# Expert tiles: TensorE turns rows two tiles and gates one tile ahead; activated gate and inner rows in two buffers

## The chip, the core and the metric

The kernel runs on one core of one Trainium2 chip. The metric is the device time of one execution in microseconds (us); lower is better. The engines are TensorE (PE in the profile; PEld are its weight loads), VectorE (DVE), ScalarE (ACT), GpSimd (POOL) and SyncE (SP, which here only issues DMAs). Each works through its own queue in order and waits for the others on counting semaphores.

## What is computed

The reference is a tower of four blocks over 8 x 256 tokens with 256 features. Each block adds an attention-like layer and a feed-forward layer, each on layer-normed rows, to the running rows h. The change touches the two feed-forward layers that route every token to 2 of 8 experts. Cut to what matters:

```python
h = h + _L0_ffn_ref(_layernorm(h), ...)   # sigmoid router
    for e in range(8):
        m = (expert_ids == e)[:, None]
        hid = silu(routed @ w1[e].T) * (routed @ w3[e].T)
        out_r = out_r + where(m, hid @ w2[e].T, 0)
    shared = silu(xf @ sw1.T) * (xf @ sw3.T) @ sw2.T
...
h = h + _L1_ffn_ref(_layernorm(h), ...)   # softmax router
    for e in range(8):
        hid = where(se == e, gelu(xd @ w_in[e] + b_in[e]), 0)
        y = y + where(se == e, hid @ w_out[e] + b_out[e], 0)
```

All matrices are 256 x 256 in float32. A program on the host packs the weights of each expert into one matrix per partition.

## The kernel before

The function `tiled_experts` serves both layers. With `gated` true (the first layer, tensors named x0_) a tile needs a gate product, an up product and an output product; with `gated` false (the second layer, x1_) it needs one inner product with a bias and an output product with a bias. They are called the gated stage and the plain stage here. A router sorts the 4096 (token, expert) pairs by expert into N = 23 tiles of 256 rows, each of one expert. Where the profile writes "x_", it is x0_ or x1_.

One tile i goes through these steps (p = i % 2 throughout):

- GpSimd gathers its 256 rows into `xin[i % 4]` by two indirect DMAs (line 587), after `turned` says that tile i-4 has been read.
- SP loads the expert's weights into `wbuf[p]` in two DMAs: the inner part w1 and w3 (line 887), then w2 (line 890). In the plain stage a third one brings the output bias `bo[p]` (line 894). The first waits until tile i-2 has used its weights, the second for the output product of tile i-2, the third for VectorE's addition of tile i-2, since there are two buffers of each. These waits stand in one queue, so the first load of tile i+1 also stands behind the w2 load (and the bias load) of tile i:

```python
e = sp.value_load(sh.tile_expert[0:1, i:i + 1], min_val=0, max_val=E - 1)
...
    sp.wait_ge(u_ready if gated else h_ready, i - 1)
sp.dma_start(wbuf[p][:, 0:W2], matrices[:, 0:W2]).then_inc(w_in[p], 16)
...
    sp.wait_ge(o_ready, i - 1)
sp.dma_start(wbuf[p][:, W2:WCOLS], matrices[:, W2:WCOLS]).then_inc(w2_in[p], 16)
```

- Gated only: VectorE scales the rows by the slot's weight (line 1074), two tiles ahead.
- TensorE turns the tile (4 transposes of 128 x 128, line 107) into a PSUM bank, and ScalarE copies that to `xT[p]` (line 1022).
- TensorE forms the gate product (line 115; float32 matmuls appear twice in the trace, so 8 records) and, gated, the up product (8 more).
- Gated: ScalarE applies Silu into `sg` (line 1036), VectorE multiplies by the up product into `hT` (line 1092). Plain: ScalarE applies Gelu with the bias into `hT` (line 1041). `sg` and `hT` exist once.
- TensorE forms the output product (line 123, 8 records). VectorE copies it to `y[p]` (line 1099), or adds the bias (line 1101), and ScalarE's queue stores `y[p]` to HBM (line 1026), 256 KB.

The order on TensorE is written out by hand: for each i the gate (and up) product of tile i, the turn of tile i+1, the output product of tile i. The gated stage runs a shared expert over all 8 blocks of rows ahead of its tiles, with the same `sg` and `hT`.

Of the kernel before, what the change touches and what calls it, by code (L numbers as in the profile page):

```python
# [18 lines left out]
ALU = mybir.AluOpType  # L19
# [4 lines left out]
P = 128  # L24
D = 256
DC = D // P
B = 8
# [32 lines left out]
def bc(ap, shape):  # L60

    return ap.unsqueeze(1).broadcast_to(shape)
# [772 lines left out]
def tiled_experts(nc, sh, name, gate, kind, attn, rows, obuf, wts, bias=None, b_out=None):  # L835
# [5 lines left out]
    with ExitStack() as ctx, Signals(nc) as signals:  # L841
# [7 lines left out]
        bo = [sb(f"bo{p}", [P, D]) for p in range(2)] if not gated else None  # L849
        xin = [sb(f"xin{p}", [P, TB, D]) for p in range(NX)]  # L850
        xT = [sb(f"xT{p}", [P, DC, TILE]) for p in range(2)]
        sg, hT = sb("sg", [P, DC, TILE]), sb("hT", [P, DC, TILE])
        y = [sb(f"y{p}", [P, TB, D]) for p in range(2)]
        y_shared = sb("y_shared", [P, B, ST, D]) if gated else None

# [17 lines left out]
        with nc.Block() as block:  # L873
# [46 lines left out]
            def _(pe):  # L920
# [14 lines left out]
                def shared_out(b):  # L935
                    pe.wait_ge(h_s, b + 1)
                    if b >= 1:
                        pe.wait_ge(y_s, b)
                    for t in range(ST):
                        last = project_rows(pe, p_o[0][:, t, :], hT, w2[SHARED], t)  # L940
                    last.then_inc(o_s, 1)

                router.tensor_logits(pe)
# [24 lines left out]
                        pe.wait_ge(xT_ready, i - 1)  # L968
                    turn(pe, p_t[i % 2], xin[i % NX], sh.ident[:]).then_inc(turned, 1)

                turn_tile(0)
                for i in range(N):
                    p = i % 2
                    pe.wait_ge(xT_ready, i + 1)
                    pe.wait_ge(w_in[p], 16 * (i // 2 + 1))
                    if gated and i == 0:
                        pe.wait_ge(h_s, B)
                    if i >= 2:
                        pe.wait_ge(h_ready, i - 1)
                    for c in range(DC):  # L980
                        last = project(pe, p_g[p][:, c, :], w1[p], xT[p], c * P)
                    last.then_inc(g_ready, 1)
                    if gated:
                        for c in range(DC):
                            last = project(pe, p_u[p][:, c, :], w3[p], xT[p], c * P)
                        last.then_inc(u_ready, 1)
                    if i + 1 < N:
                        turn_tile(i + 1)
                    pe.wait_ge(h_ready, i + 1)
                    pe.wait_ge(w2_in[p], 16 * W2_DMAS * (i // 2 + 1))  # L990
                    if gated and i == 0:
                        pe.wait_ge(y_s, B)
                    if i >= 2:
                        pe.wait_ge(y_ready, i - 1)
                    for t in range(TB):
                        last = project_rows(pe, p_o[p][:, t, :], hT, w2[p], t)
                    last.then_inc(o_ready, 1)

            @block.scalar
            def _(a):  # L1000
                router.scalar_copies(a)
                router.scalar_soft(a)
                a.preload_act_table(ACT.Silu if gated else ACT.Gelu_apprx_tanh)
                if gated:
                    def shared_y(b):
                        a.wait_ge(o_s, b + 1)
                        a.copy(y_shared[:, b, :, :], p_o[0]).then_inc(y_s, 1)

                    for b in range(B):
                        a.wait_ge(g_s, b + 1)  # L1010
                        if b >= 1:
                            a.wait_ge(h_s, b)
                        a.activation(sg[:], p_g[0], ACT.Silu).then_inc(sg_s, 1)
                        if b >= 1:
                            shared_y(b - 1)
                    shared_y(B - 1)

                def copy_turned(i):
                    a.wait_ge(turned, i + 1)
                    if i >= 2:  # L1020
                        a.wait_ge(u_ready if gated else g_ready, i - 1)
                    a.copy(xT[i % 2][:], p_t[i % 2]).then_inc(xT_ready, 1)  # L1022

                def store(i):
                    a.wait_ge(y_ready, i + 1)
                    a.dma_start(obuf[i * TILE:(i + 1) * TILE, :].rearrange("(t p) d -> p t d", t=TB), y[i % 2][:]
                                ).then_inc(stored[i % 2], 16)

                copy_turned(0)
                for i in range(N):  # L1030
                    p = i % 2
                    a.wait_ge(g_ready, i + 1)
                    if gated:
                        if i >= 1:
                            a.wait_ge(h_ready, i)
                        a.activation(sg[:], p_g[p], ACT.Silu).then_inc(sg_ready, 1)
                    else:
                        if i >= 1:
                            a.wait_ge(o_ready, i)
                        for c in range(DC):  # L1040
                            last = a.activation(hT[:, c, :], p_g[p][:, c, :], ACT.Gelu_apprx_tanh,  # L1041
                                                bias=wbuf[p][:, W2 - DC + c:W2 - DC + c + 1])
                        last.then_inc(h_ready, 1)
                    if i + 1 < N:
                        copy_turned(i + 1)
                    if i >= 1:
                        store(i - 1)
                store(N - 1)
                for p in range(2):
                    a.wait_ge(stored[p], 16 * ((N + 1 - p) // 2))  # L1050
                a.preload_act_table(ACT.Exp)

            @block.vector
            def _(v):
                def shared_hidden(b):
                    v.wait_ge(sg_s, b + 1)
                    v.wait_ge(u_s, b + 1)
                    if b >= 1:
                        v.wait_ge(o_s, b)
                    v.tensor_tensor(hT[:], sg[:], p_u[0], ALU.mult).then_inc(h_s, 1)  # L1060

                def between(at):
                    if gated and at in SHARED_AT:
# [7 lines left out]
                def scale(i):  # L1071
# [3 lines left out]
                                               router.slot_weight[:, i * TB + t:i * TB + t + 1], None, ALU.mult)  # L1075
                    last.then_inc(scaled, 1)

                if gated:
                    for b in range(len(SHARED_AT), B):
                        shared_hidden(b)  # L1080
                    scale(0)
                    scale(1)
                for i in range(N):
                    p = i % 2
                    if gated:
                        v.wait_ge(sg_ready, i + 1)
                        v.wait_ge(u_ready, i + 1)
                        if i >= 1:
                            v.wait_ge(o_ready, i)
                        else:  # L1090
                            v.wait_ge(o_s, B)
                        v.tensor_tensor(hT[:], sg[:], p_u[p], ALU.mult).then_inc(h_ready, 1)
                        if i + 2 < N:
                            scale(i + 2)
                    v.wait_ge(o_ready, i + 1)
                    if i >= 2:
                        v.wait_ge(stored[p], 16 * (i // 2))
                    if gated:
                        v.tensor_copy(y[p][:], p_o[p]).then_inc(y_ready, 1)
                    else:  # L1100
                        v.tensor_tensor(y[p][:], p_o[p], bc(bo[p][:], [P, TB, D]), ALU.add).then_inc(y_ready, 1)  # L1101


H = 16
# [1920 lines left out]
```

## Time and profile before

| | us |
|---|---|
| median of 3 runs | 2000.37 (1998.18 to 2000.41) |
| the profiled execution, its own time | 1998.74 |
| its span in the trace | 1997.0 |
| gated stage, first gate product to the last tile's copy | 359.56 to 505.8 |
| plain stage, first gate product to the last tile's addition | 886.42 to 997.2 |
| TensorE busy over the span | 1593.1 (80%) |

A page of the profile gives the busy time of each engine, the groups of instructions and what released each after an idle time. The timeline lists instructions by start time; a row merges instructions of one kind that follow each other (x8 is eight of them, and the second number is the time that they cover). In brackets at its end stands how long the engine was idle before it and who ended that. PEld rows are the better ruler for TensorE, as they follow each other without overlap in these stages. SPq and ACTq rows are the issue of DMAs; the time from an issue to the landing of its data is listed apart. In both stages all 23 tiles look alike, one every 6.28 us in the gated stage and one every 4.65 us in the plain one.

### The profile page before, as it was taken

The page shows a single profiled execution, that of the slowest core. Times are in us where ns is not written, and L with a number is a line of the kernel's source. Part 1 is how long each engine was busy: PE and PEld are TensorE (multiplying, and loading weights), DVE is VectorE, ACT ScalarE, POOL GpSimd, SP SyncE. Part 2 cuts the span into 40 slices and gives each one's busy share as a digit, 9 for nine tenths or more (in the row PEclk, how much of TensorE's full clock was granted, in tenths as well). Part 3 has the DMA queues.
Part 4 walks back from the last instruction along what each step waited for, and adds up shares of the span by engine and source line. Part 5 has one row for each costly group of instructions (what it writes and reads, how often), then busy time and mean ns, then how long its engine had stood idle before and what let it go on. Part 6 is the DMA issues. An engine that isn't in the chain of part 4 may idle for free. (4 is left out here: it accounts for less than half of the span.)

```text
span 1997.0 us, 28016 instructions
## 1 busy us (share of the span) xinstructions
PE 1593.1 (80%) x9314; PEld 1247.0 (62%) x9316; DVE 1119.0 (56%) x3119; ACT 740.0 (37%) x2060; POOL 390.2 (20%) x508
## 2 busy tenths in 40 slices
PE   2888978999699787748859898499999867888375
PEld 1777847777588455437648687277878655555232
DVE  4777746232476677641136654533333277888686
ACT  0222321111111699512213243134232136899243
POOL 3000012431531000123264000221000081010000
PEclk8999988999899899969969899699999989999688
DMA  4000021566110000138711000423222140000001
GB/s 126 1 0 0 0 89 47 156 208 187 53 32 11 1 2 2 57 91 253 210 56 33 1 1 15 159 74 114 88 73 69 33 133 9 1 2 2 0 0 42
DMA packets 72351, 121.45 MB, mean 61 GB/s; under 512 B 16800, under 2 KB 46624, under 8 KB 70176
## 3 DMA queue, kind: packets, MB, share of 16 engines
q1 hardware_dynamic: 39296, 64.25, 10.6%
q0 software_dynamic: 11712, 32.00, 5.8%
q10 hardware_dynamic: 21216, 23.60, 3.3%
q8 instruction: 68, 1.11, 0.2%
q14 instruction: 59, 0.48, 0.1%
HBM read 94.12 MB, written 25.69 MB: 60 GB/s over the span
## 5 line engine op out<-in xcount | busy, mean ns | idle before, releaser
L2674 PE MATMUL x_bank<-x_xT,x_wf 128*128 128x320 f32 x512 | 140.7, 436 | 1.4 <-ACT x_xT L2696 1.4
L2685 PE MATMUL x_bank<-x_wp,x_hT 128*128 128x256 f32 x640 | 140.3, 380 | 1.1 <-DVE x_hT L2737 1.1
L123 PE MATMUL x_bank<-x_w,x_hT 128*128 128x256 f32 x432 | 109.8, 397 | 30.7 <-ACT x_hT L1041 11.3
L2685 PEld LDWEIGHTS x_bank<-x_wp,x_hT 128*128 128x128 f32 x640 | 121.0, 190 | 19.0 <-DVE x_hT L2737 3.0
L2038 ACT ACTIVATE a_pr<-a_pr,a_negmax 128x256 f32<-128x256 f32 x256 | 127.1, 502 | 8.4 <-POOL a_negmax L1883 5.1
L115 PE MATMUL x_bank<-x_xT,x_w 128*128 128x256 f32 x552 | 128.7, 383 | 1.4 <-ACT x_xT L1022 1.4
L2674 PEld LDWEIGHTS x_bank<-x_xT,x_wf 128*128 128x128 f32 x512 | 98.1, 192 | 42.0 <-ACT x_xT L2696 1.8
L2711 ACT ACTIVATE x_r<-x_bank 128x320 f32<-128x320 f32 x128 | 55.9, 437 | 174.2 <-PE x_bank L2674 174.2
L115 PEld LDWEIGHTS x_bank<-x_xT,x_w 128*128 128x128 f32 x552 | 105.7, 192 | 16.9 <-ACT x_xT L1022 2.0
L2737 DVE TENSOR_TENSOR x_hT<-x_r 128x320 f32<-128x320 f32 x128 | 63.0, 492 | 94.7 <-ACT x_r L2711 94.7
L2450 ACT ACTIVATE a_pr<-a_pr,a_negmax 128x128 f32<-128x128 f32 (+1 forms) x256 | 113.4, 449 | 5.5 <-DVEq L2543 2.3
L123 PEld LDWEIGHTS x_bank<-x_w,x_hT 128*128 128x128 f32 x432 | 79.6, 193 | 52.7 <-ACT x_hT L1041 17.1
L2121 DVE CUSTOM_DVE_ANT_0 a_pr<-a_bank,masks 128x256 f32<-128x256 f32 x256 | 93.2, 420 | 14.3 <-PE a_bank L1937 8.1
L100 POOL TENSOR_TENSOR a_rstd<-a_mv,minus_half 128x2 f32<-128x2 f32 x48 | 36.5, 761 | 291.7 <-DVE a_mv L355 208.6
L1950 PE MATMUL a_bank<-ident,a_pr 128*128 128x128 f32 x512 | 72.3, 286 | 21.9 <-ACT a_prT L2054 21.9
L2364 PE MATMUL a_bank<-ident,a_pr 128*128 128x128 f32 x384 | 58.3, 289 | 32.3 <-ACT a_prT L2466 32.3
L2541 DVE CUSTOM_DVE_ANT_0 a_pr<-a_bank,a_mask 128x128 f32<-128x128 f32 (+1 forms) x256 | 76.2, 354 | 13.9 <-PE a_bank L2352 8.8
L1950 PEld LDWEIGHTS a_bank<-ident,a_pr 128*128 128x128 f32 x512 | 56.5, 143 | 39.7 <-ACT a_prT L2054 29.5
L2743 DVE COPY x_y<-x_bank 128x256 f32<-128x256 f32 x40 | 17.0, 424 | 105.2 <-PE x_bank L2685 105.2
L1101 DVE TENSOR_TENSOR x_y<-x_bank,x_bo 128x512 f32<-128x512 f32 x23 | 15.9, 691 | 102.7 <-PE x_bank L123 102.7
L587 POOL DMA_INDIRECT x_xin<-normed_rows,x2r_source x40 | 38.6, 964 | 172.0 <-PE x_bank L2658 133.2
L2364 PEld LDWEIGHTS a_bank<-ident,a_pr 128*128 128x128 f32 x384 | 42.2, 143 | 46.9 <-ACT a_prT L2466 40.1
(598 smaller groups left out, 3609.9 us busy)
## 6 DMA issues: line engine op xcount, KB each, us to landing
x_w<-L_ffn_experts SPq DMA_DIRECT2D x23, 512.0 KB, 4.1
x_w<-L_ffn_experts SPq DMA_DIRECT2D x46, 256.0 KB, 3.4
slot_results<-x_y ACTq DMA_DIRECT2D x46, 256.0 KB, 4.5
x_wf<-L_ffn_c_fc SPq DMA_DIRECT2D x8, 1024.0 KB, 6.2
x_wp<-L_ffn_c_proj SPq DMA_DIRECT2D x8, 1024.0 KB, 4.8
x_w<-L_ffn_experts SPq DMA_DIRECT2D x23, 257.0 KB, 4.0
slot_results<-x_y ACTq DMA_DIRECT2D x8, 640.0 KB, 6.3
x_bo<-L_ffn_b_out SPq DMA_DIRECT2D x23, 128.0 KB, 3.4
```

What stands on the lines that cost most here:

```text
L115: last = pe.matmul(out, w[:, c, m0:m0 + m], xT[:, c, :], start=(c == 0), stop=(c == chunks - 1))
L123: last = pe.matmul(out, xT[:, c, t * P:(t + 1) * P], w[:, c, :], start=(c == 0), stop=(c == chunks - 1))
L1950: last = pe.transpose(p_t[r % 2][:, kb * S + t * P:kb * S + (t + 1) * P], pr[n % 2][:, r, t, kb * P:(kb + 1) * P], sh.ident[:])
L2038: a.activation(pr[n % 2][:, r, t, :], pr[n % 2][:, r, t, :], ACT.Exp, bias=negmax[n % 2][:, r, t:t + 1], accum_out=rsum[b % 2][:, t, h:h + 1])
L2121: v.tensor_tensor_reduce(pr[n % 2][:, r, t, :], p_s[r][:, t, :], masks[:, h, t, :], 1.0, NEG, ALU.mult, ALU.max, accum_out=most[n % 2][:, ...
L2364: last = pe.transpose(p_t[r % 2][:, at:at + P], pr[n % 2][:, r, src:src + P], sh.ident[:])
L2450: a.activation(pr[n % 2][:, r, cols], pr[n % 2][:, r, cols], ACT.Exp, scale=-1.0, bias=negmax[n % 2][:, r, t:t + 1], accum_out=rsum[b % 2] ...
L2541: v.tensor_tensor_reduce(pr[n % 2][:, r, cols], p_s[r][:, cols], mask[:, cols], -float(LAT) ** -0.5, -NEG, ALU.add, ALU.min, accum_out=neg ...
L2674: last = pe.matmul(p_g[n % GB], wf[p][:, c, f * P:(f + 1) * P], xT[p][:, c, half * HALF:(half + 1) * HALF], start=(c == 0), stop=(c == DC ...
L2685: last = pe.matmul(p_o[t % 2], hT[:, f, t * P:(t + 1) * P], wp[p][:, f, :], start=(f == 0), stop=(f == FC - 1))
L2711: a.activation(r[n % GB][:], p_g[n % GB], ACT.Relu).then_inc(relu_ready, 1)
L2737: v.tensor_tensor(hT[:, f, half * HALF:(half + 1) * HALF], r[n % GB][:], r[n % GB][:], ALU.mult).then_inc(h_ready, 1)
```

## The change

TensorE's order becomes: turns of tiles 0 and 1, gate (and up) of tile 0, and then for each i the turn of tile i+2, the gate (and up) of tile i+1, the output product of tile i. ScalarE and VectorE are put in an order that fits: ScalarE copies the turned tile i+2, activates tile i+1 and stores tile i-1; VectorE scales tile i+3, multiplies tile i+1 and evicts tile i. `sg` and `hT` become pairs, so each waits for the output product two tiles back, and no longer one. SP's and GpSimd's code, the weight buffers, the bias buffers, `xin`, `xT`, `y` and the PSUM banks are as they were. The shared expert uses the first buffer of each pair.

```diff
-        sg, hT = sb("sg", [P, DC, TILE]), sb("hT", [P, DC, TILE])
+        sg, hT = ([sb(f"{n}{p}", [P, DC, TILE]) for p in range(2)] for n in ("sg", "hT"))
...
-                turn_tile(0)
-                for i in range(N):
+                def gate_up(i):
...
-                    if i + 1 < N:
-                        turn_tile(i + 1)
+
+                def rows_out(i):
+                    p = i % 2
...
-                        last = project_rows(pe, p_o[p][:, t, :], hT, w2[p], t)
+                        last = project_rows(pe, p_o[p][:, t, :], hT[p], w2[p], t)
                     last.then_inc(o_ready, 1)
+
+                turn_tile(0)
+                turn_tile(1)
+                gate_up(0)
+                for i in range(N):
+                    if i + 2 < N:
+                        turn_tile(i + 2)
+                    if i + 1 < N:
+                        gate_up(i + 1)
+                    rows_out(i)
...
-                        if i >= 1:
-                            a.wait_ge(h_ready, i)
-                        a.activation(sg[:], p_g[p], ACT.Silu).then_inc(sg_ready, 1)
+                        if i >= 2:
+                            a.wait_ge(h_ready, i - 1)
+                        a.activation(sg[p][:], p_g[p], ACT.Silu).then_inc(sg_ready, 1)
                     else:
-                        if i >= 1:
-                            a.wait_ge(o_ready, i)
+                        if i >= 2:
+                            a.wait_ge(o_ready, i - 1)
...
+                copy_turned(0)
+                copy_turned(1)
+                hidden(0)
+                for i in range(N):
+                    if i + 2 < N:
+                        copy_turned(i + 2)
                     if i + 1 < N:
-                        copy_turned(i + 1)
+                        hidden(i + 1)
                     if i >= 1:
                         store(i - 1)
...
+                def product(i):
+                    p = i % 2
+                    v.wait_ge(sg_ready, i + 1)
+                    v.wait_ge(u_ready, i + 1)
+                    if i >= 2:
+                        v.wait_ge(o_ready, i - 1)
+                    elif i == 0:
+                        v.wait_ge(o_s, B)
+                    v.tensor_tensor(hT[p][:], sg[p][:], p_u[p], ALU.mult).then_inc(h_ready, 1)
...
-                    scale(0)
-                    scale(1)
+                    for i in range(3):
+                        scale(i)
+                    product(0)
...
-                        if i + 2 < N:
-                            scale(i + 2)
+                        if i + 3 < N:
+                            scale(i + 3)
+                        if i + 1 < N:
+                            product(i + 1)
```

How this moves the instructions, first TensorE in the gated stage, tiles 1 to 3 (banks 0 and 1 hold turned rows, 2 and 3 the gate, 4 and 5 the up product, 6 and 7 the output). Before:

```order
L115 MATMUL x0_bank3<-x0_xT1,x0_w1 128x256 x4
L115 MATMUL x0_bank5<-x0_xT1,x0_w1 128x256 x4
L107 MATMUL x0_bank0<-ident,x0_xin2 128x128 x4
L123 MATMUL x0_bank7<-x0_w1,x0_hT 128x256 x4
L115 MATMUL x0_bank2<-x0_xT0,x0_w0 128x256 x4
L115 MATMUL x0_bank4<-x0_xT0,x0_w0 128x256 x4
L107 MATMUL x0_bank1<-ident,x0_xin3 128x128 x4
L123 MATMUL x0_bank6<-x0_w0,x0_hT 128x256 x4
L115 MATMUL x0_bank3<-x0_xT1,x0_w1 128x256 x4
```

After:

```order
L115 MATMUL x0_bank3<-x0_xT1,x0_w1 128x256 x4
L115 MATMUL x0_bank5<-x0_xT1,x0_w1 128x256 x4
L123 MATMUL x0_bank6<-x0_w0,x0_hT0 128x256 x4
L107 MATMUL x0_bank1<-ident,x0_xin3 128x128 x4
L115 MATMUL x0_bank2<-x0_xT0,x0_w0 128x256 x4
L115 MATMUL x0_bank4<-x0_xT0,x0_w0 128x256 x4
L123 MATMUL x0_bank7<-x0_w1,x0_hT1 128x256 x4
L107 MATMUL x0_bank0<-ident,x0_xin0 128x128 x4
L115 MATMUL x0_bank3<-x0_xT1,x0_w1 128x256 x4
```

The output product of a tile (L123) now stands behind the turn and the gate and up products of the tile after it, and the turned rows are those of two tiles on.

TensorE in the plain stage, from the output product of tile 0 before and the turn of tile 2 after. Before:

```order
L123 MATMUL x1_bank6<-x1_w0,x1_hT 128x256 x4
L115 MATMUL x1_bank3<-x1_xT1,x1_w1 128x256 x4
L107 MATMUL x1_bank0<-ident,x1_xin2 128x128 x4
L123 MATMUL x1_bank7<-x1_w1,x1_hT 128x256 x4
L115 MATMUL x1_bank2<-x1_xT0,x1_w0 128x256 x4
L107 MATMUL x1_bank1<-ident,x1_xin3 128x128 x4
L123 MATMUL x1_bank6<-x1_w0,x1_hT 128x256 x4
```

After:

```order
L107 MATMUL x1_bank0<-ident,x1_xin2 128x128 x4
L115 MATMUL x1_bank3<-x1_xT1,x1_w1 128x256 x4
L123 MATMUL x1_bank6<-x1_w0,x1_hT0 128x256 x4
L107 MATMUL x1_bank1<-ident,x1_xin3 128x128 x4
L115 MATMUL x1_bank2<-x1_xT0,x1_w0 128x256 x4
L123 MATMUL x1_bank7<-x1_w1,x1_hT1 128x256 x4
L107 MATMUL x1_bank0<-ident,x1_xin0 128x128 x4
```

Here the one gate product of the next tile stands between a turn and an output product.

ScalarE in the middle of the plain stage (L1041 and L1050 are the Gelu, L1022 and L1032 the copy of turned rows, L1026 and L1036 the store). Before:

```order
L1041 ACTIVATE x1_hT<-x1_bank3,x1_w1 128x256 x2
L1022 COPY x1_xT0<-x1_bank0 128x512
L1026 DMA slot_results<-x1_y0 128x2x256
L1041 ACTIVATE x1_hT<-x1_bank2,x1_w0 128x256 x2
L1022 COPY x1_xT1<-x1_bank1 128x512
L1026 DMA slot_results<-x1_y1 128x2x256
```

After:

```order
L1036 DMA slot_results<-x1_y0 128x2x256
L1032 COPY x1_xT0<-x1_bank0 128x512
L1050 ACTIVATE x1_hT1<-x1_bank3,x1_w1 128x256 x2
L1036 DMA slot_results<-x1_y1 128x2x256
L1032 COPY x1_xT1<-x1_bank1 128x512
L1050 ACTIVATE x1_hT0<-x1_bank2,x1_w0 128x256 x2
```

The store of a tile now follows the Gelu of the tile two on, where it followed the Gelu of the tile one on.

## Rows read from the trace of the kernel before

**Rows 1.** Windows, mid gated stage: us; busy (count) by engine, PEclk, DMA, GB/s.
```profile
434.00:459.00 25.00, 23.41 (x113) 19.81 (x112) 7.49 (x17) 4.73 (x8) 7.42 (x9) 1.00 0.70 209
```

**Rows 2.** Timeline, gated stage: start, us, engine line op, tiles, [idle before <-releaser].
```profile
428.94 3.43 PEld L115 LDWEIGHTS x_bank<-x_xT,x_w 128*128 128x128 f32 x16
...
432.40 0.57 PEld L107 LDWEIGHTS x_bank<-ident,x_xin 128*128 128x128 f32 x4
...
433.61 1.59 PEld L123 LDWEIGHTS x_bank<-x_w,x_hT 128*128 128x128 f32 x8 [0.64 <-DVE x_hT L1092]
...
435.23 3.43 PEld L115 LDWEIGHTS x_bank<-x_xT,x_w 128*128 128x128 f32 x16
...
435.64 0.69 DVE L1099 COPY x_y<-x_bank 128x512 f32<-128x512 f32 x1 [1.56 <-PE x_bank L123]
435.77 0.33 SPq L890 DMA_DIRECT2D x_w<-L_ffn_experts  x1
```

**Rows 3.** Windows, mid plain stage.
```profile
930.00:953.00 23.00, 20.54 (x100) 17.01 (x100) 3.45 (x5) 6.56 (x15) 9.38 (x10) 1.00 0.88 255
```

**Rows 4.** Timeline, plain stage.
```profile
940.00 1.70 PEld L115 LDWEIGHTS x_bank<-x_xT,x_w 128*128 128x128 f32 x8
...
941.72 0.58 PEld L107 LDWEIGHTS x_bank<-ident,x_xin 128*128 128x128 f32 x4
...
943.02 1.60 PEld L123 LDWEIGHTS x_bank<-x_w,x_hT 128*128 128x128 f32 x8 [0.73 <-ACT x_hT L1041]
...
943.14 0.34 SPq L887 DMA_DIRECT2D x_w<-L_ffn_experts  x1
...
944.65 1.70 PEld L115 LDWEIGHTS x_bank<-x_xT,x_w 128*128 128x128 f32 x8
...
945.06 0.69 DVE L1101 TENSOR_TENSOR x_y<-x_bank,x_bo 128x512 f32<-128x512 f32 x1 [3.96 <-PE x_bank L123]
...
945.92 0.33 SPq L894 DMA_DIRECT2D x_bo<-L_ffn_b_out  x1
```

**Rows 5.** Timeline, start of the gated stage: SP queue, then TensorE's first gates.
```profile
340.43 0.36 SPq L890 DMA_DIRECT2D x_w<-L_ffn_experts  x1
...
341.56 0.34 SPq L887 DMA_DIRECT2D x_w<-L_ffn_experts  x1
...
359.56 3.32 PEld L115 LDWEIGHTS x_bank<-x_xT,x_w 128*128 128x128 f32 x16 [0.96 <-ACT x_xT L1022]
```

**Rows 6.** Timeline, start of the plain stage.
```profile
880.27 0.34 SPq L894 DMA_DIRECT2D x_bo<-L_ffn_b_out  x1
...
881.38 0.34 SPq L887 DMA_DIRECT2D x_w<-L_ffn_experts  x1
...
886.42 3.06 PEld L115 LDWEIGHTS x_bank<-x_xT,x_w 128*128 128x128 f32 x8 [1.07 <-ACT x_xT L1022]
...
891.25 0.34 SPq L887 DMA_DIRECT2D x_w<-L_ffn_experts  x1
```

**Rows 7.** Line L887 in the gated stage, 345 to 500: landing of its loads.
```profile
DMA to landing us min/median/max: 3.6/4.1/5.2
```

**Rows 8.** Line L887 in the plain stage, 890 to 990: landing of its loads.
```profile
DMA to landing us min/median/max: 3.1/4.1/6.4
```

**Rows 9.** Line L887 in 881 to 882: the one load issued there.
```profile
DMA to landing us min/median/max: 3.7/3.7/3.7
```

**Rows 10.** Line L887 in 341.3 to 341.8: the one load issued there.
```profile
DMA to landing us min/median/max: 6.2/6.2/6.2
```

**Rows 11.** Line L587 in 883 to 883.5: tile 1's second gather, plain stage.
```profile
L587 POOL DMA_INDIRECT x_xin<-normed_rows,x1r_source x1: 946/946/946, 883.2 to 883.2; - x1
...
DMA to landing us min/median/max: 3.9/3.9/3.9
```

**Rows 12.** Timeline, end of the gated stage: the last tile's copy.
```profile
505.13 0.69 DVE L1099 COPY x_y<-x_bank 128x512 f32<-128x512 f32 x1 [2.09 <-PE x_bank L123]
```

**Rows 13.** Timeline, end of the plain stage.
```profile
996.47 0.69 DVE L1101 TENSOR_TENSOR x_y<-x_bank,x_bo 128x512 f32<-128x512 f32 x1 [3.96 <-PE x_bank L123]
```

More of the change, by code:

```diff
@@ L939, in shared_out @@
                     for t in range(ST):
-                        last = project_rows(pe, p_o[0][:, t, :], hT, w2[SHARED], t)
+                        last = project_rows(pe, p_o[0][:, t, :], hT[0], w2[SHARED], t)
                     last.then_inc(o_s, 1)
@@ L1012, in _ @@
                             a.wait_ge(h_s, b)
-                        a.activation(sg[:], p_g[0], ACT.Silu).then_inc(sg_s, 1)
+                        a.activation(sg[0][:], p_g[0], ACT.Silu).then_inc(sg_s, 1)
                         if b >= 1:
@@ L1027, in store, with hidden @@
                                 ).then_inc(stored[i % 2], 16)
-                copy_turned(0)
-                for i in range(N):
+                def hidden(i):
                     p = i % 2
@@ L1033, in _ @@
                     if gated:
-                        if i >= 1:
-                            a.wait_ge(h_ready, i)
-                        a.activation(sg[:], p_g[p], ACT.Silu).then_inc(sg_ready, 1)
-                    else:
-                        if i >= 1:
-                            a.wait_ge(o_ready, i)
+                        if i >= 2:
+                            a.wait_ge(h_ready, i - 1)
+                        a.activation(sg[p][:], p_g[p], ACT.Silu).then_inc(sg_ready, 1)
+                    else:
+                        if i >= 2:
+                            a.wait_ge(o_ready, i - 1)
                         for c in range(DC):
-                            last = a.activation(hT[:, c, :], p_g[p][:, c, :], ACT.Gelu_apprx_tanh,
+                            last = a.activation(hT[p][:, c, :], p_g[p][:, c, :], ACT.Gelu_apprx_tanh,
                                                 bias=wbuf[p][:, W2 - DC + c:W2 - DC + c + 1])
                         last.then_inc(h_ready, 1)
+                copy_turned(0)
[4 more added lines that the diff above has]
+                        copy_turned(i + 2)
                     if i + 1 < N:
-                        copy_turned(i + 1)
+                        hidden(i + 1)
                     if i >= 1:
@@ L1059, in shared_hidden @@
                         v.wait_ge(o_s, b)
-                    v.tensor_tensor(hT[:], sg[:], p_u[0], ALU.mult).then_inc(h_s, 1)
+                    v.tensor_tensor(hT[0][:], sg[0][:], p_u[0], ALU.mult).then_inc(h_s, 1)
                 def between(at):
@@ L1085, in _ @@
                     if gated:
[L1086 to L1092, printed above, removed]
-                        if i + 2 < N:
-                            scale(i + 2)
+                        if i + 3 < N:
+                            scale(i + 3)
+                        if i + 1 < N:
+                            product(i + 1)
                     v.wait_ge(o_ready, i + 1)
```

## The prediction

> **What bounds the kernel now.** Only two stretches of the span change, the gated stage and the plain stage, 23 tiles each. I read for each first the windows in its middle, then the timeline of one tile, then the landing times of the weight loads.
>
> In the windows TensorE is busy 23.41 of 25 us in the gated stage and 20.54 of 23 us in the plain one, at a granted clock of 1.00, while VectorE and ScalarE are busy under a third of the time; the DMA engines' share is 0.70 and 0.88 [rows 1, 3]. So TensorE sets the pace, the DMA system is not far behind, and in the plain stage it is close. The timeline of a gated tile shows where TensorE stands: the weight loads of the output product start 0.64 us late, behind VectorE's product, and that product began only when the up product had ended [rows 2]. In the plain stage the same place costs 0.73 us, behind ScalarE's Gelu [rows 4]. These are the waits that the new order covers: with the gate of the next tile ahead of the output product, the Silu, the product or the Gelu (a chain of about 1 us) have 1.7 us (plain) or 3.4 us (gated) of TensorE work over them. The tile pitch is 435.23 - 428.94 = 6.29 us gated [rows 2] and 944.65 - 940.00 = 4.65 us plain [rows 4].
>
> **Part 1, TensorE's own work per tile.** Eight loads without a wait take 1.70 us [rows 4]; the 1.59 us of the output product in the gated stage are these eight with the first one partly hidden in the wait. A gated tile without the wait is 3.43 + 0.57 + 1.70 us plus three seams of 0.02, together 5.76 us [rows 2, 4]: 0.53 us less than now. A plain tile is 1.70 + 0.58 + 1.70 + 0.06 = 4.04 us [rows 4]: 0.61 less than now. If nothing else came up, that is 23 x 0.53 + 23 x 0.61 = 26 us.
>
> **Part 2, the wait that comes in its place.** The weight buffers stay two, and SP's order stays as it is, but TensorE now needs the inner weights of tile j earlier against the events that let SP fetch them. In SP's queue the inner load of tile j stands behind the w2 load of tile j-1, which waits for the output product of tile j-3, and in the plain stage also behind the bias load of tile j-1, which waits for VectorE's addition of tile j-3. Before, the gate of tile j came behind the output product of tile j-1; now it comes ahead of it. So a loop closes over two tiles: addition of tile j-3, bias load of j-1, inner load of j, its landing, gate of j, output product of j-1, addition of j-1.
>
> Plain, from start to start of the addition: 0.86 us to the bias load's issue [rows 4]; 1.11 us on to the next inner load's issue where nothing holds it (it reads the expert's number from SBUF first) [rows 6]; L us to the landing; 1.72 us for the gate; 2.04 us from the first weight load of the output product to the addition's start (945.06 - 943.02) [rows 4]. The sum is 5.73 + L for two tiles. It equals the present 9.30 at L = 3.57, and TensorE's own 8.08 at L = 2.35. L is not known in the new order. In the stage as it runs it is 3.1 at least, 4.1 in the median and 6.4 at most [rows 8]. At the stage's start there is one load in just the new position, 1.11 us behind a bias load, while gathers run: it took 3.7 us [rows 6, 9], but there was no store to HBM beside it. I take the median, 4.1, since all the bytes of a tile, which now keep the engines busy 0.88 of the time [rows 3], have to move in any case. The pitch is then (5.73 + 4.1) / 2 = 4.92 us, 0.27 more than now: the 0.73 us wait for the Gelu turns into one of about 0.9 us for weights.
>
> Gated, the same loop without the bias: 0.13 us from the copy's start to the w2 load [rows 2], 1.13 to the inner load [rows 5], L, 3.45 for gate and up, 2.03 to the copy. That is 6.74 + L, against 11.52 of TensorE's own work: the loads stay hidden up to L = 4.78. The stage's landings are 3.6 to 5.2 us, median 4.1 [rows 7], with a load twice as large. A w2 load of 256 KB now runs just ahead of it, so it may take some tenths more; at the start, amid the loads of two tiles and the gathers, one took 6.2 us [rows 5, 10], which I leave as the outer bound. I take 5.80 us as the mean pitch, 0.04 over TensorE's own, for the tiles whose load is late.
>
> A rule of the Trainium skill speaks to L. By DMA: Bandwidth & Descriptors, section Anatomy of one DMA, a transfer takes about 2.0 us plus its bytes over 436 GB/s; that would make an estimated 2.6 us of the plain stage's 257 KB, where the rows show 4.1. With 2.6 the plain loop would be 8.33 us and the stage would gain; it is the rule for a transfer that is alone.
>
> **Part 3, starts and ends.** Gated: the gate of tile 0 starts at 359.56 as now [rows 5], since the turn of tile 1 fits into the wait for the first copy. Then come gate and up (3.45), the turn of tile 2 (0.59), gate and up of tile 1 (3.45) and the output product; the first copy to y starts at 369.1. Twenty-one pitches of 5.80 and, at the end, the last output product directly behind the one before it (1.73) put the last copy at 492.6. It is at 505.13 now [rows 12]: **-12.5 us**. With 5.76 it would be -13.4, with L at 5.2 throughout (pitch 5.97) -9.0.
>
> Plain: the turn of tile 1 now stands ahead of the gate of tile 0 and needs tile 1's second gather, issued at 883.2 and landed 3.9 later, at 887.1 [rows 11]. So the gate of tile 0 starts at about 888.0 where it started at 886.42 [rows 6]: 1.6 us lost. The inner load of tile 2, issued at 891.25 once the first Gelu was done [rows 6], goes to 892.85, lands at 896.95, and the addition of tile 1 follows at 896.95 + 1.72 + 2.04 = 900.7. Ten loops of 9.83 bring tile 21 to 999.0, and tile 22 follows 1.72 later. I take 1 us off for the last loads, which no gathers accompany any more. That is 999.7 against 996.47 [rows 13]: **+3.2 us**.
>
> **Part 4, what costs nothing.** The turns two tiles ahead need rows gathered 4 tiles back: about three pitches of time over a landing of 3.9 us [rows 11]. Scaling three tiles ahead (0.6 us of an idle VectorE) delays nobody: the product queued behind it has a whole output product of cover. The store goes out behind the Gelu two tiles on instead of one; `y[p]` is wanted again some 5.4 us after that issue in the plain stage if no load is late, and 7 if one is. That covers an ordinary store but little more; should the stores be late, VectorE's addition, the bias load and the inner load queue behind them, and this adds to the same wait. Outside the two stages nothing moves.
>
> **The sum.** -12.5 + 3.2 = -9.3 us on the profiled execution's own 1998.74, which makes 1989.4; this execution lies 1.6 under the median of the runs, so I say 1990.
>
> **The rivals.** *Short landings, both stages gain.* The inner load comes after w2 and bias loads in its queue and the store has gone by then; the 3.7 us at the start [rows 9] speak for it, the share of 0.88 against it [rows 3]. With L = 3.1, the stage's least, the plain pitch is 4.42, the first loop starts 1 us earlier and the last addition comes at about 989.7: -6.8; with -13.4 gated that is -20.2, so 1979. The time at the estimate of 2.6 us (the rule of the Trainium skill named above) would be 1973. *Late loads eat the gain, no change.* At L = 5.0 the plain stage loses 13.2 (pitch 5.37) and the gated one gains 10.8: +2.4, so 2001. *Late loads, slower.* One mechanism, the landing of the inner load behind the burst of w2, bias and gathers that the same output product sets off; it decides from L of about 5.1 in both stages. At 5.6 the plain pitch is 5.67, +19.7, the gated pitch 6.17, -4.6, together +15, so 2014. Rows for it: the longest landings, 6.4 and 6.2 [rows 8, 10]; against it, the median of 4.1. *It doesn't do what it says*: the order of instructions shows that it does, and the only thing left would be a wait that I have overlooked.
>
> **How the numbers follow.** Forecast (L plain 3.6 to 4.6): 0.58, 1984 to 1996. Short landings: 0.27, of it 0.05 for 2.6 us. No change: 0.09. Slower: 0.05; overlooked 0.01. A measurement of this kernel tells a change of about 0.2%, 4 us, from none. Of the forecast's case a hundredth comes out too small, so faster 0.84, same 0.11, slower 0.05. The range runs from the short landings at 3.1 to the edge of the case of no change, 1979 to 1999.
>
> **What would show it.** Gated: pitch 5.76 to 5.85, no wait of L123 for VectorE, at most a few waits of L115 for a weight load. Plain: L123 waits no more for the Gelu, L115 waits for DMA of its weights, 0.8 to 1 us in most tiles; SP's inner load is issued about 1.1 us behind the bias load; pitch 4.8 to 5.0, with the first addition about 3 us later than before. I am wrong if the plain pitch is near 4.1 (the loop isn't closed by the loads), if the gated pitch stays over 6 (loads late there as well), or if turns or copies wait.

## The result, and the profile after

The changed kernel is slower by 0.3%: 2006.2 us in the median of 20 runs (1999.6 to 2018.1) against 2000.2 of the kernel before in 20 runs (1995.2 to 2002.6), a ratio of 1.0032 with a 95% interval from 1.0021 to 1.0043. The forecast was 1990, in a range from 1979 to 1999. The profiled execution of the changed kernel, 2008.7 us, lies 2.5 over its median; e10 below is a second one.

| us | before | after |
|---|---|---|
| median | 2000.2 | 2006.2 |
| gated stage, first gate load to the start of the last copy | 145.57 | 138.62 |
| gated pitch, copy of tile 0 to copy of tile 21, by 21 | 6.28 | 6.07 |
| plain stage, first gather to the start of the last addition | 117.14 | 135.61 |
| plain pitch, likewise | 4.66 | 5.56 |

The stages are measured from their own beginnings, as the work ahead of them shifts by a microsecond or two from run to run. The gated stage gained 7.0 us and the plain stage lost 18.5 us in the profiled execution, whose span grew by 10.0. The head of its page:

```profile
span 2007.0 us, 28016 instructions
...
PE 1589.0 (79%) x9316; PEld 1248.9 (62%) x9316; DVE 1119.5 (56%) x3119; ACT 742.5 (37%) x2060; POOL 391.6 (20%) x508
```

**Gated stage.** The timeline, tiles in the middle of the stage (start, us, engine, line, and in brackets the idle time ahead of it), answers to [rows 2]:

```profile
422.69 3.32 PEld L115 LDWEIGHTS x_bank<-x_xT,x_w 128*128 128x128 f32 x16 [1.94 <-issue]
...
426.03 1.70 PEld L123 LDWEIGHTS x_bank<-x_w,x_hT 128*128 128x128 f32 x8
...
428.17 0.69 DVE L1121 COPY x_y<-x_bank 128x512 f32<-128x512 f32 x1 [0.98 <-PE x_bank L123]
...
428.31 0.33 SPq L890 DMA_DIRECT2D x_w<-L_ffn_experts  x1
...
429.40 0.34 SPq L887 DMA_DIRECT2D x_w<-L_ffn_experts  x1
...
434.51 3.32 PEld L115 LDWEIGHTS x_bank<-x_xT,x_w 128*128 128x128 f32 x16 [0.56 <-issue]
```

L887 is the inner load, L890 the w2 load, L115 gate and up, L123 the output product, L1121 the copy. The output product waits for nobody now: 426.03 is 3.34 after the gate began at 422.69, without a gap. In its place the gate waits: the one at 434.51 uses the load issued at 429.40, which landed 5.1 us later. Of the gates of tiles 2 to 22, 15 start 0.06 us after their load has landed. The w2 load went out 0.14 us after the copy began, the inner load 1.09 after that. This is the loop of the prediction. In the window TensorE's weight loads take 19.91 of 25 us, where they took 19.81 [rows 1]; had the tiles come closer together, it would be more:

```profile
434.00:459.00 25.00, 23.61 (x114) 19.91 (x112) 8.08 (x17) 4.81 (x9) 7.58 (x8) 1.00 0.78 210
```

And the landing of the inner loads, over the whole stage, answers to [rows 7]:

```profile
DMA to landing us min/median/max: 3.6/5.1/6.6
```

The median is 5.1 us where it was 4.1; the mean of the 21 loads is 5.2.

**Plain stage.** Timeline of five tiles, answers to [rows 4]:

```profile
947.27 0.69 DVE L1123 TENSOR_TENSOR x_y<-x_bank,x_bo 128x512 f32<-128x512 f32 x1 [8.19 <-PE x_bank L123]
...
948.13 0.33 SPq L894 DMA_DIRECT2D x_bo<-L_ffn_b_out  x1
...
949.23 0.34 SPq L887 DMA_DIRECT2D x_w<-L_ffn_experts  x1
...
951.17 0.69 DVE L1123 TENSOR_TENSOR x_y<-x_bank,x_bo 128x512 f32<-128x512 f32 x1 [3.21 <-PE x_bank L123]
...
953.10 1.59 PEld L115 LDWEIGHTS x_bank<-x_xT,x_w 128*128 128x128 f32 x8 [1.77 <-ACT x_xT L1032]
953.13 0.34 SPq L887 DMA_DIRECT2D x_w<-L_ffn_experts  x1
...
956.87 0.69 DVE L1123 TENSOR_TENSOR x_y<-x_bank,x_bo 128x512 f32<-128x512 f32 x1 [5.00 <-PE x_bank L123]
...
958.82 1.59 PEld L115 LDWEIGHTS x_bank<-x_xT,x_w 128*128 128x128 f32 x8 [1.79 <-ACT x_xT L1032]
...
958.86 0.34 SPq L887 DMA_DIRECT2D x_w<-L_ffn_experts  x1
...
962.58 0.69 DVE L1123 TENSOR_TENSOR x_y<-x_bank,x_bo 128x512 f32<-128x512 f32 x1 [5.02 <-PE x_bank L123]
...
964.53 0.34 SPq L887 DMA_DIRECT2D x_w<-L_ffn_experts  x1
965.49 2.96 PEld L115 LDWEIGHTS x_bank<-x_xT,x_w 128*128 128x128 f32 x8 [2.75 <-issue]
...
968.54 1.96 PEld L123 LDWEIGHTS x_bank<-x_w,x_hT 128*128 128x128 f32 x8
...
970.94 0.69 DVE L1123 TENSOR_TENSOR x_y<-x_bank,x_bo 128x512 f32<-128x512 f32 x1 [7.67 <-PE x_bank L123]
971.07 1.60 PEld L115 LDWEIGHTS x_bank<-x_xT,x_w 128*128 128x128 f32 x8
```

L1123 is the addition, L894 the bias load. Follow one loop: the addition starts at 947.27, the bias load goes out 0.86 later, the inner load 1.10 after that (949.23), it lands after 3.8, the gate starts at 953.10, and the addition after next at 956.87: 9.60 us for two tiles, where 5.73 + 3.8 makes 9.53. The trace blames ScalarE's copy for the gate's wait, but that copy had ended at 952.2; the landing, 0.06 us ahead of the gate, is what fits, and 15 of these 21 gates start so in the plain stage too. Fourteen gates wait, 27.1 us in all, where the 22 output products waited 16.6 us for the Gelu before. The loop from 951.17 has a load that takes 5.6 us (953.13 to the gate at 958.82) and ends at 962.58, after 11.41; the one from 956.87 has one of 6.6 us (958.86 to 965.49) and ends at 970.94, after 14.07. That is more than 5.73 + 6.6: the gate takes 2.96 us in place of 1.60 and the output product 1.96 in place of 1.71. And the gate at 971.07 had its weights at about 969.9 (issued at 964.53, landed 5.4 later), but stood behind the slow pair in TensorE's queue.

The windows of the stage (us; busy time of PE, PEld, DVE, ACT, POOL; granted clock; DMA share; GB/s), where the clock was 1.00 before [rows 3]:

```profile
907.00:930.00 23.00, 18.65 (x93) 15.59 (x91) 3.46 (x5) 7.13 (x15) 8.72 (x10) 1.00 0.81 240
930.00:953.00 23.00, 17.87 (x80) 14.92 (x80) 2.77 (x4) 5.70 (x12) 7.36 (x8) 0.93 0.72 203
953.00:976.00 23.00, 17.98 (x80) 14.92 (x80) 2.77 (x4) 5.71 (x12) 6.63 (x7) 0.93 0.79 196
```

The granted clock is 0.93 in two of three windows. Where it falls to the lower of its two levels, 1.2 GHz, eight loads take about 3.0 us in place of 1.6. Two more such places in the same timeline (in the second it is the output product that slows down):

```profile
941.94 3.06 PEld L115 LDWEIGHTS x_bank<-x_xT,x_w 128*128 128x128 f32 x8 [3.39 <-issue]
...
977.93 1.78 PEld L115 LDWEIGHTS x_bank<-x_xT,x_w 128*128 128x128 f32 x8 [2.93 <-issue]
...
979.79 3.14 PEld L123 LDWEIGHTS x_bank<-x_w,x_hT 128*128 128x128 f32 x8
```

There are five in the stage (gates at 894.41, 941.94, 965.49, 977.93 and 998.98), each behind an idle time of TensorE of 2.4 to 3.4 us. Not every such idle time has one: in e8, below, a gate behind 3.30 us runs at full speed. The landing over the stage, answering to [rows 8]:

```profile
DMA to landing us min/median/max: 3.0/4.1/6.6
```

Its median is 4.1 as before, the mean of the 21 loads 4.34. The start of the stage (L107 is the turn) went as forecast; the first gate came 9.1 us after the first gather, where it was 7.1 before:

```profile
876.64 0.72 PEld L107 LDWEIGHTS x_bank<-ident,x_xin 128*128 128x128 f32 x4 [8.01 <-DMA x_xin<-normed_rows,x1r_source]
...
878.92 0.72 PEld L107 LDWEIGHTS x_bank<-ident,x_xin 128*128 128x128 f32 x4 [1.56 <-DMA x_xin<-normed_rows,x1r_source]
```

### The profile page after: what moved, and what is told of

Same layout as the page of the kernel before. It is cut to its first block and busy times, and to the rows that moved or that the text cites. A ratio compares the mean times of both kernels' runs of the same rounds, so it can differ in the third digit from the quotient of the medians.

```text
span 2007.0 us, 28016 instructions
## 1 busy us (share of the span) xinstructions
PE 1589.0 (79%) x9316; PEld 1248.9 (62%) x9316; DVE 1119.5 (56%) x3119; ACT 742.5 (37%) x2060; POOL 391.6 (20%) x508
## 5 line engine op out<-in xcount | busy, mean ns | idle before, releaser
L115 PE MATMUL x_bank<-x_xT,x_w 128*128 128x256 f32 x552 | 137.0, 400 | 30.9 <-issue 20.1
L115 PEld LDWEIGHTS x_bank<-x_xT,x_w 128*128 128x128 f32 x552 | 106.1, 199 | 51.0 <-issue 24.7
L123 PE MATMUL x_bank<-x_w,x_hT 128*128 128x256 f32 x432 | 105.9, 390 | 9.1 <-DVE x_hT L1076 9.1
L123 PEld LDWEIGHTS x_bank<-x_w,x_hT 128*128 128x128 f32 x432 | 84.7, 197 | 22.8 <-DVE x_hT L1076 10.3
L1123 DVE TENSOR_TENSOR x_y<-x_bank,x_bo 128x512 f32<-128x512 f32 x23 | 15.9, 692 | 121.2 <-PE x_bank L123 121.2
L1974 PEld LDWEIGHTS a_bank<-ident,a_pr 128*128 128x128 f32 x512 | 56.5, 143 | 39.8 <-ACT a_prT L2078 29.6
L1032 ACT COPY x_xT<-x_bank 128x512 f32<-128x512 f32 x46 | 26.9, 587 | 127.1 <-PE x_bank L107 127.1
L587 POOL DMA_INDIRECT x_xin<-normed_rows,x2r_source x40 | 38.7, 967 | 172.1 <-PE x_bank L2682 133.3
```

Of the source, the lines that this page charges most:

```text
L115: last = pe.matmul(out, w[:, c, m0:m0 + m], xT[:, c, :], start=(c == 0), stop=(c == chunks - 1))
L123: last = pe.matmul(out, xT[:, c, t * P:(t + 1) * P], w[:, c, :], start=(c == 0), stop=(c == chunks - 1))
L1974: last = pe.transpose(p_t[r % 2][:, kb * S + t * P:kb * S + (t + 1) * P], pr[n % 2][:, r, t, kb * P:(kb + 1) * P], sh.ident[:])
```

## The experiments

Twelve runs: nine other kernels, two of them twice, and the changed kernel once more. Theory A is the loop through SP's queue; the rivals are late landings whatever the order (B), TensorE's clock (C) and an action of the stages on each other (D). A pitch or a landing of a run is from its one profiled execution.

**e1, SP's order turned.** The changed kernel, and in SP's queue:

```diff
+                inner(0)            # inner(i): value_load, wait for h_ready or u_ready, inner load
+                for i in range(N):
+                    if i + 1 < N:
+                        inner(i + 1)
+                    outer(i)        # outer(i): wait for o_ready, w2 load; plain: wait for y_ready, bias load
```

> The changed kernel with one thing moved: SP issues the inner weight load of tile i+1 ahead of the w2 load (and bias load) of tile i, so an inner load no longer stands behind a wait for an output product. Theory A (the loop through SP's queue sets the pitch): the inner load of tile j then waits only for the hidden rows of tile j-2, so the plain loop is about 2.8 us + landing for two tiles, under TensorE's own 8.1; pitch 5.76 to 5.85 gated (6.07 in the changed kernel) and 4.1 to 4.5 plain (5.4), no wait of over 2 us on a gate product; time 1975 to 1986. Theory B (the loads are late because the traffic is too dense, whatever the order they are issued in): pitches stay near 6.0 and 5.3, time 2003 to 2010. Theory C (TensorE's clock is what costs): the granted clock stays at 0.93 in the plain stage even with the loads early, time over 2000.

Measured: 1974.3 us, ratio to before 0.987 (0.986 to 0.989). The gated stage takes 128.7 us at a pitch of 5.60, the plain one 110.0 at 4.41. Timeline of the gated stage (L889 is now the inner load, L896 the w2 load):

```profile
430.33 3.32 PEld L115 LDWEIGHTS x_bank<-x_xT,x_w 128*128 128x128 f32 x16
430.33 0.33 SPq L896 DMA_DIRECT2D x_w<-L_ffn_experts  x1
...
433.68 1.70 PEld L123 LDWEIGHTS x_bank<-x_w,x_hT 128*128 128x128 f32 x8
...
434.23 0.34 SPq L889 DMA_DIRECT2D x_w<-L_ffn_experts  x1
...
435.95 0.33 SPq L896 DMA_DIRECT2D x_w<-L_ffn_experts  x1
```

Gate and up, output product and turn follow without a gap. The inner load (434.23) goes out 3.9 us behind a w2 load and 1.7 ahead of the next. The windows, gated and early plain:

```profile
434.00:459.00 25.00, 25.00 (x128) 22.02 (x127) 9.18 (x19) 5.00 (x9) 7.55 (x8) 1.00 0.83 221
890.00:907.00 17.00, 17.00 (x88) 14.94 (x88) 2.77 (x4) 5.82 (x13) 8.41 (x10) 1.00 0.97 305
```

and the landing of the gated inner loads:

```profile
DMA to landing us min/median/max: 3.3/4.2/5.9
```

Theory A holds and B falls: with more traffic (221 and 305 GB/s against 210 and 229) nobody waits in these windows. The gated landing is 4.2 us again. What the changed kernel has and e1 has not is a w2 load issued 1.1 us ahead, and also gathers and a store right beside the inner load (428.85, 430.10 and 430.35 around 429.40). The kernel before tells these apart: it has the gathers and the store beside the load, the w2 load 3.5 us ahead, and a median landing of 4.1 us [rows 7]. Its timeline:

```profile
432.95 0.34 SPq L887 DMA_DIRECT2D x_w<-L_ffn_experts  x1
...
433.25 0.37 ACTq L1026 DMA_DIRECT2D slot_results<-x_y  x1
...
433.49 0.94 POOL L587 DMA_INDIRECT x_xin<-normed_rows,x0r_source  x1 [4.09 <-PE x_bank L107]
```

So the extra 1.0 us goes with the w2 load close ahead. Whether it counts that it is in the same queue, or only that its bytes move at the same time, no run separates. The plain stage of e1 still has eight waits, 10.5 us in all and one of them over 2 us on a gate, against the expectation; five of the eight lie behind 920, after a stretch in which the DMA engines are nearly full (share 0.95 to 0.97 from 890 to 930). That this fullness causes them was not tested. The granted clock over e1's plain stage is 0.96, so theory C alone does not hold either.

**e2 and e12, the same move in the kernel before.**

> The kernel before with the same move in SP's queue and nothing else. Theory A: in the old order of TensorE the inner loads come some 6 us ahead of their use and nobody waits for them, so the time stays within 0.2% of before, 1996 to 2004. If issuing the inner load earlier is worth something by itself (theory B2: the SP order is a gain of its own), it is faster by 4 us or more.

Measured: 2012.2 us, ratio 1.0062 (1.0047 to 1.0076): slower, against the expectation. e12 is the same kernel, run for its trace:

> e2 once more for a trace, since the profile of e2 was a disturbed one. Theory A' (formed on e2's time, 12 us over before): in the old order of TensorE the w2 load of tile i now stands behind the inner load of tile i+1, which waits for tile i-1's up product or Gelu, and so goes out about a gate and a Gelu later; the output product (L123 of the old order) then waits for its w2 or bias in the plain stage, and the gate products wait for nobody. Theory B2: waits for gate weights. Time 2008 to 2014.

2010.5 us in one run. The gated stage is as before (145.57), the plain one takes 129.8 at a pitch of 5.27. L889, L896 and L900 are inner, w2 and bias load:

```profile
941.57 0.33 SPq L896 DMA_DIRECT2D x_w<-L_ffn_experts  x1
...
942.09 0.33 SPq L900 DMA_DIRECT2D x_bo<-L_ffn_b_out  x1
...
948.43 1.60 PEld L123 LDWEIGHTS x_bank<-x_w,x_hT 128*128 128x128 f32 x8 [2.52 <-issue]
```

The bias issued at 942.09 landed after

```profile
DMA to landing us min/median/max: 6.3/6.3/6.3
```

us, that is at 948.4, and the output product at 948.43 waited for it (0.73 us before [rows 4], 2.52 here). It is the stage's longest landing of a bias (median 4.1), but the pattern is general: 17 of the 22 output products behind the first start 0.06 to 0.10 us after their bias has landed, and their waits sum to 28.0 us in place of 16.6. In the kernel before, those biases lay ready 1.4 us ahead or more. Theory A' holds: a bias load queued behind an inner load that itself waits for a Gelu goes out later. SP's order has to follow TensorE's: over the whole kernel either change alone costs time, both together gain.

**e3 and e4, one stage at a time.** `tiled_experts` of before for the other stage.

> The new order in the gated stage alone; the plain stage runs the old function. Theory A: -7 us (the gated stage of the changed kernel took 138.6 us from first gate to last copy against 145.6 before), so about 1993. If the two stages act on each other (theory D: say through the clock or through what is stored), the parts do not add up to the +6 of the whole with e4.

> The new order in the plain stage alone; the gated stage runs the old function. Theory A: +12 to +18 us (the plain stage of the changed kernel took 135.6 us from its first gather to its last addition against 117.1), so 2012 to 2018, with TensorE's gate products waiting for weights and the granted clock under 1.00 in the stage. Theory D as in e3.

e3: 1992.7 us, 0.9963 (0.9950 to 0.9975), gated stage 139.4 at a pitch of 6.11, inner loads in 5.2 us. e4: 2011.8 us, 1.0070 (1.0056 to 1.0084), plain stage 128.3 at 5.22. The medians are 6.5 under and 12.6 over the 1999.2 of before on that chip and add up to +6.1, where the whole gave +6.0. With intervals of 2.5 to 2.8 us to either side on each of the two, an action of the stages on each other of a few us could hide, but none is needed: theory D is not supported. One of the plain stage's windows in e4:

```profile
953.00:976.00 23.00, 18.59 (x84) 15.66 (x85) 2.77 (x4) 5.64 (x12) 6.59 (x8) 0.93 0.89 207
```

**e5 and e6, three weight buffers, bias buffers three or two.**

```diff
-                        sp.wait_ge(u_ready if gated else h_ready, i - 1)    # if i >= 2
+                        sp.wait_ge(u_ready if gated else h_ready, i - 2)    # if i >= 3; o_ready alike
...
-                            sp.wait_ge(y_ready, i - 1)
+                            sp.wait_ge(y_ready, i - 2)                      # e5 only
```

> The changed kernel with three weight buffers and three bias buffers in turn, SP's order as it was (inner, w2, bias, tile by tile); each wait of SP then looks three tiles back. Theory A: the loop spans three tiles, (5.7 + 4.3) / 3 = 3.3 us plain and (6.7 + 5.1) / 3 = 3.9 us gated, both under TensorE's work, so the waits for weights go: pitch near 5.6 gated and 3.9 to 4.5 plain, time 1972 to 1984. Theory B (loads late whatever their issue time): time over 2000.

> Three weight buffers, but the bias buffers left at two, so that in the plain stage SP still waits for the addition two tiles back before it goes on to the next inner load, whose buffer is long free. Theory A (the place in SP's queue, not the room in the buffers): the gated stage gains as in e5, the plain stage stays in the loop of 5.73 us + landing with a pitch of 4.9 to 5.5; time 1990 to 2001, 12 us or more over e5. Theory A2 (too few weight buffers is what counts): as e5, 1972 to 1984.

e5: 1971.2 us, 0.9858 (0.9844 to 0.9873), pitches 5.60 and 4.19. e6: 1997.2 us, 0.9982 (0.9973 to 0.9991), pitches 5.60 and 5.50. In e5 the gated inner loads land as late as in the changed kernel:

```profile
DMA to landing us min/median/max: 3.6/5.3/7.1
```

and no gate of that stage waits for them, since they are issued a tile earlier. In e6 the weights have room and the plain stage is as slow as in the changed kernel (L1126 addition, L895 bias load, L888 inner load):

```profile
902.67 0.69 DVE L1126 TENSOR_TENSOR x_y<-x_bank,x_bo 128x512 f32<-128x512 f32 x1 [3.71 <-PE x_bank L123]
...
903.53 0.33 SPq L895 DMA_DIRECT2D x_bo<-L_ffn_b_out  x1
...
904.63 0.34 SPq L888 DMA_DIRECT2D x_w<-L_ffn_experts  x1
```

The bias load goes 0.86 us behind the addition and the inner load 1.1 behind that, as in the loop. So for the inner load it is the place in the queue behind the wait for the addition that counts, and not the room in its own buffers: theory A2 falls. A third bias buffer, which moves that wait a tile back, is what e5 has more.

**e7, no bias loads.**

> The changed kernel without the bias loads of the plain stage after the first two tiles (later tiles add the first two tiles' bias rows, so this part of the work is left out). The inner load of the next tile then stands behind the w2 load alone: 5.0 us + landing for two tiles in place of 5.73, and 128 KB less traffic a tile. Theory A: plain pitch 4.4 to 4.8 (5.6 in the changed kernel's trace, 5.2 in e4), time 1985 to 1996. If the wait for the addition is not part of the loop: no change from 2006 beyond the missing traffic, 2002 or more.

1994.0 us, 0.9973 (0.9963 to 0.9982). The plain pitch is 4.81, just over the expectation, in a profiled execution (2003.4 us) that is the slowest of the eleven; the loop, 5.0 + 4.2 (the mean landing), makes 4.6. The bias load and the wait ahead of it are part of the loop. This kernel leaves out 128 KB a tile as well, but the mean landing hardly moved (4.2 against 4.3), so less traffic is not what shortens the loop.

**e8, e10, e11, the clock.**

```diff
+                    if not gated:
+                        turn(pe, p_t[i % 2], xin[i % NX], sh.ident[:])
                     turn(pe, p_t[i % 2], xin[i % NX], sh.ident[:]).then_inc(turned, 1)
```

> The changed kernel; in the plain stage TensorE turns each tile twice into the same bank (0.57 us more work a tile, the same result), which falls into its wait for weights. Theory C (part of the loss is the clock, which falls in the long waits, so that a gate and an output product take 3.0 in place of 1.7 us): the granted clock of the plain stage rises from 0.93 towards 1.00 and the time falls by 2 to 8 us from the 2006 of the changed kernel. Theory A alone (the loop, at any clock): no change or up to 4 us more.

> The changed kernel itself once more, beside e11 on the same chip, as the measure for it: 2004 to 2008.

> e8 once more (the plain stage turns each tile twice), beside the changed kernel on the same chip, since the 2.7 us between them were within the two intervals. Theory C (the clock is part of the loss): faster than e10 by 2 us or more, granted clock of the plain stage 0.98 to 1.00 against 0.92 to 0.95. Otherwise equal to e10 or slower by up to 3 us.

e8: 2003.5 us, 1.0025 (1.0011 to 1.0039). e10: 2007.5, 1.0038 (1.0024 to 1.0051). e11: 2003.8, 1.0025 (1.0012 to 1.0037). A window of e8's plain stage:

```profile
930.00:953.00 23.00, 20.50 (x113) 17.88 (x113) 3.24 (x5) 6.53 (x14) 8.49 (x9) 1.00 0.78 225
```

and the one gate of e8 behind a long idle time:

```profile
962.04 1.59 PEld L115 LDWEIGHTS x_bank<-x_xT,x_w 128*128 128x128 f32 x8 [3.30 <-issue]
```

The clock is 1.00 throughout e8's four windows of the stage. In e11 it is 0.93 in two of them, where two gates at 3.06 us remain, and 0.97 over the stage against 0.96 in e10: less than the 0.98 that was expected. With 13 us more of TensorE work (23 x 0.57) the kernel is not slower, and by the medians 3.7 us faster than e10 on the same chip. The means of all runs (26 of the changed kernel, 24 with the fill) differ by 2.2 us with an interval from -0.1 to 4.6. So the times favour theory C and don't settle it. The traces say more. Take for each the mean landing L, (5.73 + L) / 2, and add what gates and output products took beyond 1.6 and 1.7 us where the clock was low, spread over 21 pitches:

| plain stage, us | after | e10 | e4 | e11 | e8 |
|---|---|---|---|---|---|
| mean landing of 21 loads | 4.34 | 4.40 | 4.23 | 4.17 | 4.23 |
| loop, (5.73 + L) / 2 | 5.03 | 5.07 | 4.98 | 4.95 | 4.98 |
| low clock, a tile | 0.37 | 0.22 | 0.14 | 0.14 | 0 |
| sum | 5.40 | 5.29 | 5.12 | 5.09 | 4.98 |
| pitch measured | 5.56 | 5.35 | 5.22 | 5.20 | 5.07 |

The pitches follow the sum with 0.06 to 0.16 left over each time.

**e9, the two remedies together.**

> Three weight and bias buffers (e5) and SP's inner load ahead of w2 and bias (e1), together. Theory A: with either of the two the loop is already open, the gated stage has no wait left (pitch 5.60 in e1 and e5) and the plain stage is near what the DMA engines carry (share 0.86 in both), so the two together give nothing that adds up: 1968 to 1974, within 0.3% of e5. If the landing time still matters, the plain pitch of 4.19 in e5 falls to about 4.0 and the time to 1966 or less.

1970.0 us, 0.9851 (0.9837 to 0.9865), 1.3 under e5, which ran on another chip, and the two intervals overlap. The plain pitch is 4.06:

```profile
900.00:920.00 20.00, 20.00 (x104) 17.59 (x103) 3.46 (x5) 7.12 (x15) 9.66 (x11) 1.00 0.95 299
```

In this window (900 to 920) the DMA engines are busy 0.95 at 299 GB/s, and TensorE has no gap. e5 and e9 are the fastest versions, 1.4 to 1.5% under the kernel before; e1 gets nearly there without another buffer.

## Why the prediction was wrong

- **What bounds the kernel, and part 1** were right in kind. The waits for VectorE's product and the Gelu are gone, and TensorE's own gated tile is 5.60 us in e1, e5, e6 and e9, where I had 5.76. Where no weights are late the gain is there: 145.6 to 128.7 us in the gated stage.
- **Part 2, the mechanism**, was right for the loop: addition, bias load, inner load, landing, gate and output product are what the trace shows, term by term (0.86, 1.10, L, then 3.8), and e1, e5, e6 and e7 open it or leave it as they should. Its sizes were not, and it had no term for the clock; these are the two steps that failed.
- **Part 2, gated, the size of L** failed. I took "some tenths more" than 4.1, with 5.80 us as the pitch; with the w2 load 1.1 us ahead the median is 1.0 more (5.1 to 5.4 in the eight traces with that order, 4.1 to 4.2 in the five without it). (6.74 + 5.2) / 2 is 5.97, and 6.07 was measured: -7.0 us in place of -12.5. The last 0.10 stays open. The row that I had left as an outer bound, 6.2 [rows 10], pointed there.
- **Part 2, plain, the step from L to the pitch** failed, and it is the larger error: a pitch of 4.92 forecast, 5.56 in the profiled execution (5.35 in e10, 5.22 in e4), and +18.5 us in place of +3.2. Three things, in the profiled execution: the mean counts and not the median, 4.34 against 4.1, which makes 5.03; the clock: in the five places named above gates and output products took longer than their 1.6 and 1.7 us, by about 7.8 us together, 0.37 a tile; and 0.16 a tile are left. At 971.07 above, a late load of one loop held up the gate of the other in TensorE's in-order queue by 1.2 us; that this makes up the 0.16 is not shown. I had put the loop's constant parts at the full clock, with nothing for what a longer wait does to it, although the stage's start showed a gate of 3.06 us behind an idle time [rows 6]. The waits came out longer than said, too: 0.8 to 1 us in most tiles forecast, 1.9 in the mean of the fourteen measured.
- **Part 3** was right at the start of the plain stage (2.0 us against 1.6). The 1 us taken off for the last loads can't be made out among the waits.
- **The rivals.** The nearest one was on the page, late loads in both stages, slower from L of about 5.1; I gave it 0.05, by the median landing of the old order. The gated stage did have that landing. In the plain stage a mean of 4.3 was enough, because the clock and the queue made the loop dearer than 5.73 + L. The rule of the Trainium skill (DMA: Bandwidth & Descriptors, Anatomy of one DMA: 2.0 us plus bytes over 436 GB/s), an estimated 2.6 us for 257 KB, would have led further away: the shortest of the stage's 21 loads took 3.0, the median 4.1. That section states the rule for DMAs issued by GpSimd; the weight loads here are issued by SP.

## What to carry to other kernels

When TensorE's order is moved ahead, move the queue that fetches its weights in the same way: a load whose buffer is free still waits for whatever wait stands ahead of it in that queue. Write the loop down from the buffer's last use back to its next, price the landing at the place in the burst that it will have then (not where it has it now), take the mean, and add to a long wait on TensorE the slower clock that may follow it, here about 1.5 us a time. A third buffer for all that the queue waits on opens the loop as well; a third for a part of it does not.

## What the runs showed of the hardware that I had not expected

- A load of 512 KB issued 1.1 us behind one of 256 KB in the same queue landed in 5.1 to 5.4 us (medians of eight traces); with that load 3.1 us or more ahead in mid-stage, in 4.1 to 4.2 (five traces), at the same or higher traffic (e1: 221 GB/s).
- After five idle times of 2.4 to 3.4 us in the changed kernel the granted clock was at the lower level for some microseconds, so that eight loads took 3.0 in place of 1.6 us. After others it was not: in e8 after 3.30 us, in e4 after 2.63 at 943.10, where eight loads took 1.59. The Trainium skill tells of such a gate that slows TensorE after waits for DMA (TensorE: Matmul & The Clock Gate, HAM oscillation); these traces agree in kind.
- The DMA engines carried 295 to 310 GB/s in the plain stage of e1 and e9, at a share of 0.95 to 0.97, with stores, gathers and loads mixed; the 255 GB/s before [rows 3], at a share of 0.88, were a fifth less.
